# Attention scores from two-part queries and keys, matmuls paired in the row halves, and the product with V in pieces of 256 queries

**Profile.** One profiled execution on the slowest core, in us unless ns is written; L12 is line 12 of the kernel. 1 busy time (PEld: TensorE's weight loads), 2 busy tenths in 40 slices (PEclk: granted clock), 3 DMA queues, 4 the chain that ended last, 5 costly groups with the idle time before them and its releaser, 6 DMA issues.

```text
span 1717.1 us, 24877 instructions
## 1 busy us (share of the span) xinstructions
PE 1574.2 (92%) x7476; PEld 772.8 (45%) x7476; DVE 1080.4 (63%) x1819; ACT 814.1 (47%) x1440; POOL 349.8 (20%) x247
## 2 busy tenths in 40 slices
PE   4677798988999999999999999999998999999996
PEld 2243474433674222222222222222224688888885
DVE  6744475416888888888888888888315624343433
ACT  1233230144445777677767777777860222222221
POOL 6344300021012666667600000000000000000000
PEclk8887799999999999999999999999999999999998
DMA  8000010168845444333433333321056300101010
GB/s 267 5 5 5 15 60 25 49 202 246 219 168 147 94 94 83 89 83 80 94 59 57 57 59 58 52 41 23 9 153 180 133 0 1 50 0 49 0 49 25
DMA packets 98437, 132.45 MB, mean 77 GB/s; under 512 B 10912, under 2 KB 53024, under 8 KB 98272
## 3 DMA queue, kind: packets, MB, share of 16 engines
q1 hardware_dynamic: 91256, 105.37, 25.0%
q0 software_dynamic: 6912, 25.17, 4.9%
q10 hardware_dynamic: 136, 0.28, 0.1%
HBM read 92.25 MB, written 38.54 MB: 76 GB/s over the span
## 4 chain that ended last, share of the span: by engine, by line
PE 75%; issue 8%; DVE 8%; POOL 3%; ACT 3%; DMA 2%; SPq 1%; DVEq 0%; ACTq 0%; POOLq 0%
PE psum L1449 15%; PE psum L1326 14%; PE psum L1439 12%; PE psum L1509 10%; PE psum L1522 5%; PE psum L1315 3%; PE psum L1488 2%; PE psum L1368 2%; PE psum L1357 1%; PE psum L1359 1%; PE psum L1358 1%; ACT probs L745 1%; POOL rstd L551 1%; PE psum L1231 1%; DVE mx L1002 1%
## 5 line engine op out<-in xcount | busy, mean ns | idle before, releaser
L1002 DVE TENSOR_REDUCE mx<-psum 128x1 f32<-128x512 f32 x1024 | 639.4, 683 | 141.3 <-PE psum L1326 139.4
L745 ACT ACTIVATE probs<-psum 128x512 f32<-128x512 f32 x1024 | 531.8, 603 | 195.2 <-PE psum L1439 195.2
L1326 PE MATMUL psum<-kst,qst 96*128 96x512 bf16 x1024 | 385.6, 384 | 26.5 <-DVE nml L1016 8.6
L1439 PE MATMUL psum<-qst,kst 98*128 98x512 bf16 x1024 | 383.8, 382 | 7.5 <-ACT probs L745 6.6
L1449 PE MATMUL psum<-probs,vg 128*32 128x512 f32 x2048 | 272.5, 604 | 0.1
L1326 PEld LDWEIGHTS psum<-kst,qst 96*128 96x128 bf16 x1024 | 97.6, 97 | 358.0 <-DVE mx L1002 274.5
L1509 PE MATMUL psum<-x3h,tern_sb 128*128 (+1 forms) x512 | 199.3, 389 | 0.8 <-DVE x3l L1135 0.8
L1509 PE MATMUL psum<-x3l,tern_sb 128*128 (+1 forms) x512 | 199.2, 389 | 0.0
L623 POOL TENSOR_TENSOR rstd<-varr,mhalf 128x4 f32<-128x4 f32 x8 | 8.1, 1012 | 848.4 <-DVE varr L1122 848.4
L1164 DVE SCALAR_TENSOR_TENSOR hid<-psum,pc,sg 128x512 f32<-128x512 f32 x64 | 48.0, 750 | 176.6 <-ACT sg L777 176.6
L1439 PEld LDWEIGHTS psum<-qst,kst 98*128 98x128 bf16 x1024 | 98.4, 98 | 106.5 <-ACT probs L745 45.9
(11 more groups left out here) (194 smaller groups left out, 1648.3 us busy)
## 6 DMA issues: line engine op xcount, KB each, us to landing
wabs<-tern POOLq DMA_DIRECT2D x24, 512.0 KB, 4.6
qk_dram<-parts SPq DMA_DIRECT2D x16, 768.0 KB, 3.5
qst<-qk_dram SPq DMA_DIRECT2D x96, 128.0 KB, 4.2
kst<-qk_dram SPq DMA_DIRECT2D x96, 128.0 KB, 6.7
wraw<-tern POOLq DMA_DIRECT2D x24, 512.0 KB, 3.8
v_dram<-vpad SPq DMA_DIRECT2D x16, 512.0 KB, 3.7
vg<-v_dram SPq DMA_DIRECT2D x16, 512.0 KB, 4.8
x1t<-x_feat SPq DMA_DIRECT2D x4, 1024.0 KB, 10.5
```

The costliest lines, as they stand in the source:

```text
L745: nc.scalar.activation(probs[n % (2 * GH)][:, a * HALF:a * HALF + HALF], psum[:, score_bank(c, e), :], ACT.Exp, scale=DK ** -0.5).then_inc ...
L1002: nc.vector.tensor_reduce(mx[c % 2][:, j, qt, a:a + 1], psum[:, max_bank(c, m), :], AX.X, ALU.max).then_inc(mx_read, 2)
L1326: mm(psum[:, max_bank(c, m), :], qst[c % 3][0:SR, j, P * qt:P * qt + P], kst[c % 3][0:SR, j, a * HALF:a * HALF + HALF], start=True, stop=T ...
L1439: mm(psum[:, score_bank(c, e), :], kst[c % 3][0:SR + 2, j, P * kt:P * kt + P], qst[c % 3][0:SR + 2, j, a * HALF:a * HALF + HALF], start=Tr ...
```

**Starting point.**

| what | value |
|---|---|
| median of 3 runs | 1724.05 us (1722.95 to 1732.72) |
| the profiled execution's own time | 1718.94 us |
| its span in the trace | 1717.1 us |
| TensorE matmul / weight load busy | 92% / 45% of the span |
| VectorE busy | 63% |
| ScalarE busy | 47% |
| GpSimd busy | 20% |
| granted TensorE clock, mean | 0.964 |
| 780 to 1060 us (280 us): matmul / VectorE / ScalarE busy | 270.46 / 237.60 / 199.08 us |
| start of `copy_o` of two groups in a row | 1014.53 and 1061.38 us |
| starts of three feed-forward matmuls in a row (L1509, 32-bit operands, 512 columns) | 1499.66, 1499.88, 1500.11 us |
| starts of `gather` in the last group | 1249.62, 1252.01, 1254.41 us |

**Task.**

```python
HIDDEN = 512
HEADS = 32
D_K = HIDDEN // HEADS        # 16
q, k, v = (proj(w_q), proj(w_k), proj(w_v))      # x @ w.T, split in heads
scores = jnp.einsum('bhqd,bhkd->bhqk', q, k) / jnp.sqrt(jnp.float32(D_K))
attn = jax.nn.softmax(scores, axis=-1)
out = jnp.einsum('bhqk,bhkd->bhqd', attn, v)
out = out.transpose(0, 2, 1, 3).reshape(B, S, HIDDEN)
return jnp.einsum('bse,oe->bso', out, w_o)
```

**Patch.** The query and key values are split in two 32-bit parts (FP32R and the rest) in place of three BF16 parts, so three products of parts fill 48 rows. Two heads share a stack: one in rows 0 to 47, one from row 64. The order of heads is changed so that maxima alternate between the halves and the score behind each is in the other half. The middle part's pass on ScalarE and the last part's on VectorE go. The product with V is issued in pieces of 256 queries, after every second pair, and `copy_o` in two halves. GpSimd sets all of `kst` to one, not two rows of it.

```diff
@@ -142,8 +142,7 @@
         sq_ = ExitStack()
-        parts = [sb(sq_, f"parts{i}", [P, 3, L], BF16) for i in range(2)]
-        resid = [sb(sq_, f"resid{i}", [P, L]) for i in range(2)]
+        parts = [sb(sq_, f"parts{i}", [P, 2, L], F32R) for i in range(2)]
...
@@ -164,14 +163,14 @@
                 early.close()
-            qst[i], kst[i] = sb(at, f"qst{i}", [P, GH, L], BF16), sb(at, f"kst{i}", [P, GH, L], BF16)
+            qst[i], kst[i] = sb(at, f"qst{i}", [P, GH // 2, L], F32R), sb(at, f"kst{i}", [P, GH // 2, L], F32R)
         vg = [sb(at, f"vg{i}", [P, KT, GH * 2 * DK]) for i in range(3)]
         o_sb = sb(at, "o_sb", [P, L])
         wraw = sb(at, "wraw", [P, L])
         mx = [sb(at, f"mx{i}", [P, GH, KT, 2]) for i in range(2)]
         nm = sb(at, "nm", [P, GH * KT])
-        nmh = sb(at, "nmh", [GH * KT, P], BF16)
-        nml = sb(at, "nml", [GH * KT, P], BF16)
+        nmh = sb(at, "nmh", [GH * KT, P], F32R)
+        nml = sb(at, "nml", [GH * KT, P], F32R)
...
@@ -260,8 +259,9 @@
 
-        Q_PART, K_PART = (0, 0, 1, 0, 2, 1), (0, 1, 0, 2, 0, 1)
-        SR = 6 * DK
+        Q_PART, K_PART = (0, 0, 1), (0, 1, 0)
+        SR = 3 * DK
+        RT = P // 2
...
@@ -276,6 +276,14 @@
             return first_maxima[at:at + count] if n >= (5 if kind == "v" else 2) else []
+
+        def maximum_of(m):
+
+            return m // 8, m // 4 % 2, m % 2, m // 2 % 2
+
+        def score_of(e):
+
+            return e // 8, e // 2 % 2, 1 - e % 2, e // 4 % 2
...
@@ -355,11 +363,16 @@
 
-                rows = lambda w, n: qk_dram[w, n].rearrange("(g j d) t -> g d j t", j=GH, d=DK)[i * 3 + c] if isinstance(i, int) else \
-                    qk_dram[w, n].rearrange("(g j d) t -> g d j t", j=GH, d=DK)[bass.ds(i * 3 + c, 1)].rearrange("o d j t -> (o d) j t")
+                def rows(w, n, r):
+                    heads = qk_dram[w, n].rearrange("(g p r d) t -> r g d p t", p=GH // 2, r=2, d=DK)[r]
+                    return heads[i * 3 + c] if isinstance(i, int) else heads[bass.ds(i * 3 + c, 1)].rearrange("o d p t -> (o d) p t")
+
+                if isinstance(i, int) and i * 3 + c < 3:
+                    sp.wait_ge(ones_ready, i * 3 + c + 1)
                 for st, w, order in [((qst, 0, Q_PART), (kst, 1, K_PART))[k] for k in which]:
-                    for m, n in enumerate(order):
-                        sp.dma_start(st[c % 3][DK * m:DK * m + DK, :, :], rows(w, n)).then_inc(ld_stack[c % 3], 16)
+                    for r in range(2):
+                        for m, n in enumerate(order):
+                            sp.dma_start(st[c % 3][RT * r + DK * m:RT * r + DK * m + DK, :, :].bitcast(F32), rows(w, n, r)).then_inc(ld_stack[c % 3], 16)
...
@@ -369,15 +382,16 @@
                 for r, src in ((0, nmh), (1, nml)):
-                    sp.dma_start(nm_dram[r], src[:, :]).then_inc(st_nm, 16)
+                    sp.dma_start(nm_dram[r], src[:, :].bitcast(F32)).then_inc(st_nm, 16)
                 at_least(sp, st_nm, i, 3 * 32, 32 * (c + 1))
-                sp.dma_start(qst[c % 3][SR:SR + 2, :, :].rearrange("r j t -> r (j t)"), nm_dram.rearrange("r p t -> r (p t)")).then_inc(ld_nm[c % 3], 16)
+                for r in range(2):
+                    sp.dma_start(qst[c % 3][RT * r + SR:RT * r + SR + 2, :, :].bitcast(F32), nm_dram.rearrange("n (p r q) t -> r n p (q t)", p=GH // 2, r=2)[r]).then_inc(ld_nm[c % 3], 16)
 
             def store_parts(u):
                 b, w, c = UNITS[u]
                 sp.wait_ge(lo_ready, u + 1)
                 r0 = b * D + P * c
-                sp.dma_start(qk_dram[w, :, r0:r0 + P, :].rearrange("n p t -> p n t"), parts[u % 2][:, :, :]).then_inc(st_parts[u % 2], 16)
+                sp.dma_start(qk_dram[w, :, r0:r0 + P, :].rearrange("n p t -> p n t"), parts[u % 2][:, :, :].bitcast(F32)).then_inc(st_parts[u % 2], 16)
...
@@ -597,10 +611,10 @@
                     for k in range(2):
-                        nc.gpsimd.memset(kst[k][SR:SR + 2, :, :], 1.0).then_inc(ones_ready, 1)
+                        nc.gpsimd.memset(kst[k][:, :, :].bitcast(F32), 1.0).then_inc(ones_ready, 1)
                         pool.wait_ge(ones_ready, k + 1)
             pool.wait_ge(qk_done, 2 * KC)
-            nc.gpsimd.memset(kst[2][SR:SR + 2, :, :], 1.0).then_inc(ones_ready, 1)
+            nc.gpsimd.memset(kst[2][:, :, :].bitcast(F32), 1.0).then_inc(ones_ready, 1)
...
@@ -694,10 +708,6 @@
 
-            def mid_part(u):
-                act.wait_ge(r1_ready, u + 1)
-                nc.scalar.activation(parts[u % 2][:, 1, :], resid[u % 2][:, :], ACT.Copy).then_inc(mid_ready, 1)
-
...
@@ -730,33 +739,31 @@
                     high_weights(u + 2)
-                if u < NU - 1:
-                    mid_part(u)
                 if u < 10:
                     abs_chunk(NT + u - 2)
 
             def group(i, c):
                 first = isinstance(i, int) and 3 * i + c == 0
                 for e in range(2 * GH * KT):
-                    n, a = e // 2, e % 2
+                    kt, p, r, a = score_of(e)
                     at_least(act, score_done, i, 192, 64 * c + e + 1)
                     if e % (2 * GH) == 0:
-                        at_least(act, pv_done, i, 48, 16 * c + 2 * (n // GH) - 2)
-                    nc.scalar.activation(probs[n % (2 * GH)][:, a * HALF:a * HALF + HALF], psum[:, score_bank(c, e), :], ACT.Exp, scale=DK ** -0.5).then_inc(exp_done, 1)
-                    if e == 2 and first:
-                        mid_part(NU - 1)
-                    if e == 2 * GH - 1 and not first:
-                        copy_o(i, c - 1)
-
-            def copy_o(i, c):
-                at_least(act, pv_done, i, 48, 16 * c + 16)
-                at_least(act, st_o, i, 3 * 128, 128 * c)
-                nc.scalar.activation(o_sb[:, :], psum[:, 4:6, :].rearrange("p a t -> p (a t)"), ACT.Copy).then_inc(o_ready, 1)
+                        at_least(act, pv_done, i, 48, 16 * c + 2 * kt - 2)
+                    nc.scalar.activation(probs[GH * (kt % 2) + 2 * p + r][:, a * HALF:a * HALF + HALF], psum[:, score_bank(c, e), :], ACT.Exp, scale=DK ** -0.5).then_inc(exp_done, 1)
+                    if e in (5, 9) and not first:
+                        copy_o(i, c - 1, e // 9)
+
+            def copy_o(i, c, a):
+                at_least(act, pv_done, i, 48, 16 * c + 15 + a)
+                if a == 0:
+                    at_least(act, st_o, i, 3 * 128, 128 * c)
+                nc.scalar.activation(o_sb[:, a * HALF:a * HALF + HALF], psum[:, 4 + a, :], ACT.Copy).then_inc(o_ready, 1)
 
             over_groups(act, group)
-            copy_o(0, NGRP - 1)
-
-            act.wait_ge(o_ready, NGRP)
+            for a in range(2):
+                copy_o(0, NGRP - 1, a)
+
+            act.wait_ge(o_ready, 2 * NGRP)
...
@@ -985,19 +992,14 @@
 
-            def first_part(u):
+            def lo_part(u):
                 dve.wait_ge(hi_ready, u + 1)
-                if u >= 2:
-                    dve.wait_ge(lo_ready, u - 1)
-                nc.vector.tensor_tensor(resid[u % 2][:, :], psum[:, qk_banks(u), :].rearrange("p a t -> p (a t)"), parts[u % 2][:, 0, :], ALU.subtract).then_inc(r1_ready, 1)
-
-            def last_part(u):
-                dve.wait_ge(mid_ready, u + 1)
-                nc.vector.tensor_tensor(parts[u % 2][:, 2, :], resid[u % 2][:, :], parts[u % 2][:, 1, :], ALU.subtract).then_inc(lo_ready, 1)
+                nc.vector.tensor_tensor(parts[u % 2][:, 1, :], psum[:, qk_banks(u), :].rearrange("p a t -> p (a t)"), parts[u % 2][:, 0, :].bitcast(F32), ALU.subtract).then_inc(lo_ready, 1)
 
             def maximum(i, c, m):
 
-                qt, j, a = m // (2 * GH), m // 2 % GH, m % 2
+                qt, p, r, a = maximum_of(m)
+                j = 2 * p + r
...
@@ -1068,15 +1068,13 @@
                     nc.vector.tensor_scalar(nthr[:, :], thr[:, :], -1.0, None, ALU.mult).then_inc(thr_ready, 1)
-                first_part(u)
+                lo_part(u)
                 if u + 1 < NU:
                     first_maxima_of("u", u + 1, 0, 2)
                 if u + 2 < NU:
                     low_weights(u + 2)
                 if u + 1 < NU:
                     first_maxima_of("u", u + 1, 2)
-                if u < NU - 1:
-                    last_part(u)
...
@@ -1316,14 +1312,15 @@
 
-                qt, j, a = m // (2 * GH), m // 2 % GH, m % 2
+                qt, p, r, a = maximum_of(m)
+                k = slice(RT * r, RT * r + SR)
                 if m == 0:
                     pe.wait_ge(ld_stack[c % 3], ((i + c // 3) + 1) * 192)
                 if m == 2:
                     at_least(pe, nmt_read, i, 3, c)
 
                 at_least(pe, mx_read, i, 2 * 192, 2 * (64 * c + m - 2))
-                mm(psum[:, max_bank(c, m), :], qst[c % 3][0:SR, j, P * qt:P * qt + P], kst[c % 3][0:SR, j, a * HALF:a * HALF + HALF], start=True, stop=True).then_inc(mx_done, 1)
```

(78 more changed lines are left out.)

**Predicted.** In attention the limit was to pass from TensorE to VectorE at about 2.5 us a half-step. 1724 us less 73 (14 groups), 4 (last group) and 4 (projections), plus 6 for waits and imperfect pairing, gave about 1649 us, range 1625 to 1705.

**Outcome.** The kernel now needs 3.1% less time.

The kernel became faster: 1669.09 us (1664.28 to 1686.18, 4 runs) against 1724.22 us, ratio 0.9685, 95% interval [0.9642, 0.9728]. The profiled execution took 1664.28 us, its span is 1662.5 us, at a mean granted clock of 0.948; the other three had 0.934 to 0.942.

A forecast was written before the change was run, and what follows sets the result against it.

The forecast's parts named there:

- Halves run together: Attention half-steps: matmuls in the two row halves run together, so eight take about 0.9 to 1.0 us.
- middle case: Attention: 32-bit weight loads of 0.188 us don't overlap each other; eight take 1.50 us, half-step 2.85 us, no change.
- The limit passes to VectorE: Attention half-step: VectorE limits at about 2.5 us, TensorE needing 2.2 to 2.35 us and ScalarE 2.06 us.
- cutting the product once more: Attention: the product with V in two adds its start and drain again, about 0.25 us, 1.35 us in all.
- 0.85 us for what a half-step holds beyond its eight matmuls: Attention before the change: 0.85 us of the 2.85 us half-step pass before the next maximum, beyond eight matmuls.
- its own two terms of 1.00 and 0.1 us: Attention before the change: product takes 1.00 us from its start to the next maximum, and about 0.1 us ahead.
- The pieces as a pure cost: Attention: cutting the product in two was counted only as about 0.25 us more on TensorE.
- 14 groups save 73 us: Attention groups 1 to 14: each half-step gains 0.33 us, each group 5.2 us, all 14 groups 73 us.
- The last group 4 us: Last attention group, without maxima: its step of 2.40 us may near ScalarE's 2.06 us, saving another 4 us.
- The projections 4 us faster: Projections: paired maxima give some 4 us; the dropped ScalarE and VectorE passes lie off TensorE's path.
- The way to slower: Attention: halves don't run together, matmuls keep 0.22 to 0.23 us pitch; about 1795 us; slower by over 1%: chance 0.07.

**Why the prediction was right, and where its steps were off.**

**The outcome.** 1649 us was forecast, 1625 to 1705 us as the range, and 1669 us measured. Of the 75 us that were forecast as gain 55 came. In the two traces 15 of the missing 20 us lie in the projections, 4 in the attention, and about 1 in stages that the change doesn't touch. The main cause of the gain is that maxima and scores in different row halves run together and that, with the product with V in two pieces, VectorE is fed without a gap: a half-step of attention (four maxima and four score matmuls, and the product for 512 queries) fell from 2.85 us to 2.47 to 2.49 us, a group of 16 half-steps from 46.9 to 40.6 us. Neither part does it alone. Pairing with the product undivided took 1762 us: its half-step stayed at 2.86 us, and a last group at the lower clock made it slower than before. The pieces without pairing took 1767 us (3.09 us a half-step), and both together 1669 us.

**Halves run together: right.** At one and the same granted clock of 0.50, the lower level of 1.2 GHz, two pairs and a piece of the product (256 queries) take 2.16 us in the changed kernel, and 3.01 us in the kernel with all four matmuls between two pieces put in one half. This agrees with the Trainium skill, TensorEngine Tiling (Array Packing), Key Properties, by which different tiles load weights and multiply in parallel. The weight loads of 0.188 us, taken as a middle case, did not stop it: with the product undivided the second and third pair start 0.23 us apart.

**The limit passes to VectorE at 2.49 us: right, but by a hair.** TensorE was forecast at 2.2 to 2.35 us a half-step with room to spare. With VectorE's maxima taken over half the scores it still took 2.48 us, and VectorE idled 0.96 us of them. The mis-sized term is the switch between pairs and product. The prediction gave 0.25 us for cutting the product once more. The trace after has 0.57 us from a piece to the first pair, 0.34 us from the first to the second pair and 0.33 us from there to the next piece, 1.24 us twice per half-step. Pairs that follow pairs in mid-stream start 0.23 us apart, so the first pair behind a piece and the last in front of one cost about 0.1 us more each, four times per half-step. With four pairs at 0.23 us the product in two pieces comes to 1.56 us, in place of the forecast 1.35. The Trainium skill, TensorEngine Tiling (Array Packing), Key Properties, has it that a change of tiling mode drains TensorE; on the way into the product the trace agrees, with 0.33 us in place of 0.23 us. The extra 0.1 us behind a piece is not shown to be that change: with all matmuls in one half, a matmul behind a mere wait was followed after 0.34 us too, while in the kernel before, with BF16 operands, the one behind the product was followed after 0.22 us (906.73 and 906.95 us). The weight load in front of it takes 0.183 us in 32 bits and 0.095 us in BF16; whether that is the reason was not tried. The prediction also named 0.85 us for what a half-step holds beyond its eight matmuls; 2.85 - 8 x 0.22 is 1.09 us, which its own two terms of 1.00 and 0.1 us give and its sum used.

**The pieces as a pure cost: wrong.** The prediction counted them as 0.25 us of TensorE and nothing else. They are what makes the pairing pay: undivided, the product and its way in hold back new maxima for 1.5 us, the fourth maximum waits for one of three banks, and the half-step stays at 2.86 us, set by a circle of TensorE and VectorE, though both could do it in less than 2.5 us.

**14 groups save 73 us: 59 us came, and two errors stood against each other.** Over the 13 periods from group to group that the traces show, the gain was 616.9 - 558.1 = 58.8 us. Away from the jumps it is about 78 us (13 x 6.0, from 46.9 to 40.8 us on average). The prediction had 5.2 us a group: it took the half-steps' 0.33 us where 2.85 - 2.49 = 0.36 us came, and left out that waits at the group's turn shrink a little as well. Against that stand some 27 us that are lost behind the loop's three jumps back, 8 us before the change, so 20 us net, of which it said nothing. There TensorE idles 2.8, 4.3 and 3.4 us, and the clock falls to 0.50 behind it, once for 27 us, in which the half-step takes 4.32 us (twice 2.16 us). The first group too has such a stretch, of 21 us against 7 us before, and gained only 2.7 us. With the loop written out the changed kernel took 1634 us, 35 us less, and the kernel before 1713 us, 16 us less than its 1730. With the loop written out in both kernels the change is worth about 0.9489 / 0.9908 = 0.958, against 0.9685 with the loop.

**The last group 4 us: about right.** The last group fell from 36.2 to 32.8 us, and the last two together from 77.4 to 70.6 us; in the last group ScalarE runs without a gap, 16 exponentials in 8.83 us. This gain belongs to the pieces and not to the pairing: the kernel before with the product in pieces alone had 33.2 us there.

**The projections 4 us faster: wrong, they became 11 us slower.** Among the projections a pair of maxima stands between full-height matmuls. The timeline after shows what that costs:

```profile
530.87 0.40 PE L1356 MATMUL psum<-x2h,wl 128*128 128x512 f32 x1
531.20 0.50 PE L1323 MATMUL psum<-kst,qst 48*128 48x512 f32 x2
531.63 0.50 PE L1354 MATMUL psum<-x2h,wh 128*128 128x512 f32 x1
```

It is 0.33 us into the pair and 0.43 us out of it, so the two maxima cost more than two BF16 maxima did. Twelve full-height matmuls and two maxima took 3.42 us (pairs at 483.55 and 486.97 us), against 3.23 us before (first maxima at 483.52 and 486.75 us): 0.19 us in each of 28 halves of a unit, about 5 us. The stage of units 2 to 15 became 4.3 us longer. It took 94.5 us in all four traces with paired maxima, and 90.2 to 90.3 us in the three with BF16 maxima. The pairs do run together there: with both maxima of a pair in one half the stage took 102.2 us.

The stage of V's projections became 7.0 us longer (96.5 to 103.5 us), and most of that is the same cost. Eleven times it has eight projection matmuls and four maxima; such a step took 4.90 us before and takes 5.41 us after, 5.6 us in all. Timelines of the maxima, before and then after:

```profile
426.48 0.81 PE L1326 MATMUL psum<-kst,qst 96*128 96x512 bf16 x3
431.38 0.81 PE L1326 MATMUL psum<-kst,qst 96*128 96x512 bf16 x3
```

```profile
430.60 0.73 PE L1323 MATMUL psum<-kst,qst 48*128 48x512 f32 x3
436.01 0.73 PE L1323 MATMUL psum<-kst,qst 48*128 48x512 f32 x3
```

The longest single wait of that stage grew, ScalarE's for a store of V to 7.49 us, as the queue was busy with the loads of `kst` for 8.56 us, 4.68 us before. But ScalarE's waits for these stores add up to 12.7 us in both traces, so they don't explain the rest. The 4 us up to the first unit lie ahead of all changed work, and that landmark scatters from 342 to 349 us over the traces of both kernels and their variants.

**The way to slower did not come.** It was that the halves don't run together and each matmul keeps its own start, at about 1795 us. The kernel with all matmuls between two pieces put in one half took 2500 us, as the clock stayed at 0.50 for all but the first 5 us of the attention; at full clock it would be an estimated 1880 us.

**What to carry to other kernels.**

Row-half pairing pays in proportion to how many pairs stand between two switches to another shape: price the way in and out (0.1 us each here) as well as the pair, and don't expect a lone 32-bit pair between full-height matmuls to beat two BF16 matmuls (3.42 us against 3.23 us with twelve others). When one engine gets faster, walk once round the circle of buffers: a long product without new work for the consumer, and three banks, kept a half-step at 2.86 us that either engine could do in 2.5. And look at what a stall costs behind it: at the loop's jump the slow clock cost more than the idle time, and writing out 16 groups won another 35 us.

**What the runs showed of the hardware that was not expected.**

- Four 32-bit matmuls of 48 to 50 rows in one row half after another, between pieces of the product, left the granted clock at 0.50 for 1500 us, with TensorE busy all the time (1040.00 of 1040.00 us in one window); the same work in pairs came back to 1.00 within 27 us.
- Behind 2.8 to 4.3 us of idle TensorE at the jumps the clock fell to 0.50 in the changed kernel; behind 2.3 to 2.9 us in the profiled execution of the kernel before it did not. The lengths do not part the cases neatly: with the product undivided it fell behind 2.4 and 2.7 us, in the kernel before with the pieces alone behind 2.8 to 3.2 us, and at the start of the attention behind 1.65 us in the kernel before and 2.07 us in the changed one. But for the 1500 us above, the stretches behind these waits lasted 3 to 28 us. What decides stays open.
- A wait is not needed for a long fall: with the product undivided the last group ran at 0.50 for 58 us, and no idle time of TensorE above 0.5 us stands in the 10 us in front of it.
- A stop of the pairs by the product costs 0.1 us on each side at full clock. At 0.50 it is 0.59 us from the first pair behind a piece to the second, and 0.55 us from there to the next piece; against the 0.43 us from start to start in the kernel with all matmuls in one half, that is 0.16 and 0.12 us, so it grows less than the stream does.
